# An audio tower on eight cores: row maxima sent from SBUF to SBUF, the expert value product in two column groups, two weight differences on VectorE

**Trace summary.** How to read it: one execution, slowest core, us unless ns; L and a number is a source line. 1 busy time by engine, 2 the same in 40 slices (tenths; PEclk the granted TensorE clock), 3 DMA queues, 4 the chain that set the end, 5 groups by cost and what they waited for, 6 DMA issues and landing times.

```text
span 173.2 us, 3313 instructions; the slowest of 8 cores (172.9 to 173.2 us)
## 1 busy us (share of the span) xinstructions
PE 159.0 (92%) x1171; PEld 112.5 (65%) x1171; DVE 112.8 (65%) x251; ACT 90.2 (52%) x149; POOL 51.1 (29%) x94
## 2 busy tenths in 40 slices
PE   7988799999989999998998999999999899899980
PEld 2545599898678757655654564644458675679970
DVE  5289662923694886798899857857145768968130
ACT  3178296048227722746645759877940235484420
POOL 7719438310379311022212105013040415300000
PEclk9999999999999999999999999999999999999999
DMA  4796640000000000000000000000000000000002
GB/s 108 189 276 135 192 90 0 2 0 0 4 2 0 4 0 4 4 9 3 0 7 3 3 7 0 0 9 0 6 0 0 0 0 2 4 0 4 0 0 67
DMA packets 6324, 4.90 MB, mean 28 GB/s; under 512 B 2879, under 2 KB 5992, under 8 KB 6309
## 3 DMA queue, kind: packets, MB, share of 16 engines
q1 hardware_dynamic: 5827, 4.48, 10.4%
q10 hardware_dynamic: 482, 0.21, 0.5%
HBM read 4.33 MB, written 0.36 MB: 27 GB/s over the span
## 4 chain that ended last, share of the span: by engine, by line
PE 71%; DVE 16%; POOL 4%; ACT 3%; issue 3%; POOLq 0%; DVEq 0%; ACTq 0%
PE ps L769 9%; PE ps L869 9%; PE ps L823 6%; PE ps L699 6%; PE ps L846 6%; PE ps L804 5%; PE ps L960 5%; PE ps L690 4%; PE ps L778 4%; DVE mpart L1248 3%; DVE cv L1189 3%; PE ps L949 3%; PE ps L711 2%; PE ps L792 2%; PE ps L727 2%
## 5 line engine op out<-in xcount | busy, mean ns | idle before, releaser
L1077 ACT ACTIVATE pt<-ps 125x750 f32<-125x750 f32 (+2 forms) x42 | 31.7, 797 | 12.6 <-PE ps L846 12.2
L1248 DVE TENSOR_REDUCE mpart<-ps 125x2 f32<-125x750 f32 (+2 forms) x30 | 27.2, 937 | 4.0 <-PE ps L823 2.7
L769 PE MATMUL ps<-hs,ws 128*128 128x376 f32 x108 | 20.4, 342 | 1.7 <-DVE hs L1200 1.1
L1534 POOL TENSOR_SCALAR_AFFINE_SELECT pt<-pt 125x500 f32<-125x500 f32 x16 | 10.1, 639 | 39.6 <-ACT pt L1077 39.6
L769 PEld LDWEIGHTS ps<-hs,ws 128*128 128x128 f32 x108 | 18.4, 188 | 3.5 <-DVE hs L1200 1.8
L823 PE MATMUL ps<-ks,qs 64*125 64x376 f32 (+2 forms) x108 | 17.8, 364 | 0.8 <-ACT pt L1077 0.3
L869 PE MATMUL ps<-pt,vaug 125*32 125x375 f32 (+2 forms) x216 | 17.5, 418 | 0.0
L846 PE MATMUL ps<-qs,ks 64*125 64x376 f32 (+2 forms) x108 | 15.9, 355 | 0.4 <-ACT pt L1077 0.3
L823 PEld LDWEIGHTS ps<-ks,qs 64*125 64x125 f32 x108 | 9.2, 181 | 8.5 <-issue 3.6
L846 PEld LDWEIGHTS ps<-qs,ks 64*125 64x125 f32 x108 | 8.6, 182 | 9.0 <-ACT pt L1077 3.5
L1248 DVE TENSOR_REDUCE m<-ps 125x2 f32<-125x750 f32 (+2 forms) x12 | 10.9, 934 | 4.2 <-PE ps L711 4.2
(11 more groups left out here) (217 smaller groups left out, 306.2 us busy)
## 6 DMA issues: line engine op xcount, KB each, us to landing
W<-w_dram SPq DMA_DIRECT2D x3, 384.0 KB, 8.3
R<-rows_dram SPq DMA_DIRECT2D x1, 626.5 KB
W<-w_dram SPq DMA_DIRECT2D x1, 432.0 KB, 9.8
W<-w_dram SPq DMA_DIRECT2D x1, 312.0 KB
W<-w_dram SPq DMA_DIRECT2D x1, 288.0 KB, 10.2
W<-w_dram SPq DMA_DIRECT2D x4, 72.0 KB
xT<-xt_dram SPq DMA_DIRECT2D x1, 282.8 KB, 4.1
xT<-xt_dram SPq DMA_DIRECT2D x1, 279.8 KB, 8.0
```

The source lines that it names most:

```text
L769: mm = nc.tensor.matmul(d[:, BANK * s:BANK * s + FCUT], gated(wsum[a], n)[:, k, 128 * s:128 * (s + 1)], hsum[low][:, k, u], start=(k == a ...
L1077: ins = nc.scalar.activation(heads_pt[:, n % PSLOTS, h:h + heads, a:HALF].rearrange("p (k o) c -> p o k c", o=2), ring(key)[0:P, :].rearra ...
L1248: ins = nc.vector.tensor_reduce(dst, ring(key)[0:P, :].rearrange("p (o k c) -> p o k c", o=2, k=pairs)[:, :, :, 0:n], AX.X, ALU.max)
L1534: ins = nc.gpsimd.affine_select(out=diag, in_=diag, compare_op=ALU.is_ge, fill=0.0, base=0, pattern=[[0, HG], [1, P]], channel_multiplier=-1)
```

**Old kernel.**

| what | before |
|---|---|
| time, median of 3 runs | 175.27 us (175.21 to 175.35) |
| profiled execution, its own time | 174.88 us |
| its span, slowest core | 173.2 us |
| PE busy | 159.0 us (92%) |
| DVE / ACT / POOL busy | 112.8 / 90.2 / 51.1 us |
| chain that ended last, by engine | PE 71%, DVE 16%, POOL 4%, ACT 3% |
| granted clock of PE | 9 of 10 or more in every slice |

**Task.**

```
h = tok(x)                                  # conv, gated product, normalization (4 x 750 x 192)
h = h + attn(layernorm(h))                  # 12 causal heads of 16
h = h + ffn(layernorm(h))

def ffn(x):                                 # E = 3 experts, HD = 64
    gate = softmax(relu(x @ Wg1 + bg1) @ Wg2 + bg2)
    top_w, top_i = top_k(gate, 2);  top_w = softmax(top_w)
    for e in range(3):
        ve = x @ Wv[e] + bv[e]              # expert 0: conv on q; expert 1: 4 further keys, masked off
        att = masked_softmax(q[e] @ k[e].T * HD ** -0.5, causal)
        ys[e] = att @ ve
    w_e = sum(one_hot(top_i, 3) * top_w)    # weight of each expert for each token, one of them 0
    return concat(ys[e] * w_e) @ Wp + bp
```

**Modification.** Three parts, a new merged order, and new places for the warming matmuls.

1. The maxima went from `mrow` to DRAM and from there to `qs`, a write and then two reads for each group and half. Now the rows of `mrow` are ordered by head, and four transfers go from `mrow` to `qs` directly.
2. In the expert value product the turned weights were the stationary operand and the values the moving one, with a column of ones for the sum. Now the values (64 columns) are the stationary operand, in two column groups: experts 0 and 1, or, for expert 2, even and odd key tiles. The result is already turned, so `o2` is gone. The sum comes from the exponential, and the weight of the expert is applied after the projection, on DVE.
3. The low part of the weights of the second and third gate block is computed on DVE instead of POOL.

```diff
-    m += [[("pf", e)] for e in EORDER]
-    return m + [[("o2", 1)], [("o2", 0), ("p2",), ("st",)]]
+    m += [[("pf", ALONE, j), ("p2", ALONE, j), ("p2", PAIR, j)] for j in range(TT)] + [[("pf", PAIR, j)] for j in range(TT)]
+    return m + [[("cf", ALONE)], [("cf", PAIR)], [("st",)]]
...
-WARMERS = {('xp', 1, 1, 0): 5, ('s1', 0, 1, 3, 0, 1): 2, ('yt', 1, 0): 1, ('s2', 0, 0, 0, 2): 1,
-           ('px', 1, 1): 1, ('s2', 1, 0, 2, 0): 1, ('s1', 1, 1, 5, 1, 0): 1, ('ot', 1): 1, ('yt', 2, 1): 1,
-           ('px', 2, 2): 1}
+WARMERS = {('xp', 1, 0, 0): 2, ('px', 1, 2): 5, ('s2', 0, 0, 0, 2): 1, ('s2', 0, 0, 1, 0): 1,
+           ('s2', 0, 0, 0, 0): 1, ('ot', 1): 1, ('sf', 1, 2): 1, ('px', 1, 1): 7}
...
                     sp.wait_ge(*done("mt", g, u))
-                    sp.dma_start(rowsd[g, u], mrow[:, g, u, :].bitcast(F32)).then_inc(rows_w[g][u], 16)
-                    sp.wait_ge(rows_w[g][u], 16)
-                    heads = rowsd[g, u].rearrange("(a n o t) c -> o a n (t c)", a=2, n=PAIRS, o=2)
-                    for o in range(2):
-                        sp.dma_start(qs[64 * o:64 * o + 2, PAIRS * g:PAIRS * (g + 1), FCUT * u:FCUT * u + HALF].bitcast(F32), heads[o]).then_inc(rows_r[g][u], 16)
+                    for k in range(HG):
+                        r, n = slice(64 * (k % 2), 64 * (k % 2) + 2), PAIRS * g + k // 2
+                        sp.dma_start(qs[r, n, FCUT * u:FCUT * u + HALF].bitcast(F32).rearrange("a (t c) -> a t c", t=TT),
+                                     mrow[2 * TT * k:2 * TT * (k + 1), g, u, :].bitcast(F32)).then_inc(rows_r[g][u], 16)
...
                 elif what == "pf":
-                    e = key[1]
-                    for j in range(TT):
-                        pe.wait_ge(*done("px", e, j))
-                        n = 2 * (j + 1)
-                        for i in range(n):
-                            mm = nc.tensor.matmul(d[0:P, 128 * j:128 * j + HD + 1], own_turned(e, j)[:, P * i:P * (i + 1)],
-                                                  v2[:, i, e, :], start=(i == 0), stop=(i == n - 1))
+                    _, g, j = key
+                    n = 2 * (j + 1)
+                    for e in (ALONE,) if g == ALONE else range(2):
+                        pe.wait_ge(*done("px", e, j))
+                    for i in range(n):
+                        for x in range(2):
+                            if g == ALONE and x != i % 2:
+                                continue
+                            e = ALONE if g == ALONE else x
+                            mm = nc.tensor.matmul(d[HD * x:HD * (x + 1), 0:P], v2[:, i, e, :], own_turned(e, j)[:, P * i:P * (i + 1)],
+                                                  start=(i == x if g == ALONE else i == 0), stop=(i >= n - 2 if g == ALONE else i == n - 1))
                 elif what == "p2":
-                    for k in sorted(range(NK), key=lambda k: at(("o2", k))):
-                        pe.wait_ge(*done("o2", k))
-                        last = at(("o2", k)) == NK
-                        for j in range(TT):
-                            mm = nc.tensor.matmul(d[0:P, BANK * j:BANK * j + D], yTf[:, k, P * j:P * (j + 1)], W[0:KH, k, O_WP:O_WP + D],
-                                                  start=not last, stop=last)
+                    _, g, j = key
+                    if g == ALONE:
+                        mm = nc.tensor.matmul(d[0:P, 0:D], yf[:, 1, j, :], wp[:, 1, :], start=True, stop=True)
+                    else:
+                        for x in range(2):
+                            r = slice(HD * x, HD * (x + 1))
+                            mm = nc.tensor.matmul(d[0:P, BANK * x:BANK * x + D], yf[r, 0, j, :], wp[r, 0, :], start=True, stop=True)
...
                     ins = nc.scalar.activation(own_pt(j), score_columns(ring(("sf", scores_of(e), j))[0:P], e, j), ACT.Exp,
-                                               bias=mf[:, j, e:e + 1])
+                                               bias=mf[:, j, e:e + 1], accum_out=sums[:, j, e:e + 1])
...
+                elif what == "pf":
+                    _, g, j = key
+                    act.wait_ge(*full(*key))
+                    ins = nc.scalar.activation(yf[:, int(g == ALONE), j, :], ring(key)[:, 0:P], ACT.Copy)
...
+                elif what == "ws" and key[1]:
+                    n = key[1]
+                    dve.wait_ge(*halfway(*key))
+                    ins = nc.vector.tensor_tensor(gated(wsum[1], n), gated(W3, n), gated(wsum[0], n), ALU.subtract)
...
+                elif what == "cf":
+                    then(nc.vector.reciprocal(wl[:, 0, :, c], sums[:, :, c]))
+                    ins = nc.vector.tensor_tensor(wl[:, 1, :, c], wl[:, 0, :, c], z[:, 10, :, c], ALU.mult)
+                elif what == "p2":
+                    if g == ALONE:
+                        ins = nc.vector.scalar_tensor_tensor(res[:, j, :], d[:, 0:D], wl[:, 1, j, ALONE:E], h1o[:, 1, j, :], ALU.mult, ALU.add)
+                    else:
+                        for x in range(2):
+                            ins = nc.vector.scalar_tensor_tensor(res[:, j, :], d[:, BANK * x:BANK * x + D], wl[:, 1, j, x:x + 1], res[:, j, :],
+                                                                 ALU.mult, ALU.add)
+                            if not x:
+                                then(ins)
...
-                elif what == "ws" and key[1]:
-
-                    n = key[1]
-                    pool.wait_ge(*halfway(*key))
-                    ins = nc.gpsimd.tensor_tensor(gated(wsum[1], n), gated(W3, n), gated(wsum[0], n), ALU.subtract)
```

More of the change, by code:

```diff
@@ L168 @@
 ORDER = merged(r"""
[L169 to L172, removed]
+    a2b2c2XaybAzdadbyYe2zAc2dZd2y2e2Af3AeBf2gzgzg3B2g2C2BCDCDBDg2CD2gE6j3EiEm2k2E!p2nl2nEon3HopH2p2n2Go2IohI
+    Lo2pJLJM2qLpqLWLqLW2MrMWqWLrLrLW2rL2KW3LNsWFMsMWsMW3M2KW3sM2O2W2NW3NOMWONWN2WO2WOWOt2NOW2tN2W2ON2P2W4PtN
+    WP2WL%P2WP2W2(3&(2PW2QW2&W(QWQ(x2Q2W2Q3WQ2WuW2MW3,W3,R3vR),w2V2+2*2+4T-2/2+U2./2-/#:.<.=#S#;:3;#2;#;>#2:
+    ;^?N@]$<2[>=>=_
 """)
 BANKS_OF = {"xe": 1, "xp": 2, "yp": TT, "nt": 2, "qk": 1, "tp": 2, "s1": 2, "s2": 2, "v": 2, "mt": 1, "yt": 1, "ot": 2, "p": 2, "n2": 2,
-            "fk": 1, "fq": 1, "vg": 2, "pf": 1, "o2": 1, "p2": TT}
+            "fk": 1, "fq": 1, "vg": 2, "pf": 1}
 def banks_of(key):
@@ L183, in banks_of @@
         return TT if key[1] else 2
+    if what == "p2":
+        return 1 + (key[1] == PAIR)
     if what == "sf" and key[1] == PAIR:
@@ L193, in in_ring @@
         return False
-    return key[0] in BANKS_OF or key[0] in ("sf", "px")
+    return key[0] in BANKS_OF or key[0] in ("sf", "px", "p2")
 def what_part(key):
@@ L225, in after_heads @@
         return key[2] > 0
-    return key[0] in ("pf", "o2", "p2") or key[0] in ("ot", "p", "n2", "fk", "vg") and key[-1] == 1
+    return key[0] in ("pf", "p2") or key[0] in ("ot", "p", "n2", "fk", "vg") and key[-1] == 1
 def banks_in_turn():
@@ L269, in kind @@
     return what
-FILLED_BY_TILE = ("p", "p2")
-DONE_BY_TILE = ("n1", "no", "p2")
+FILLED_BY_TILE = ("p",)
+DONE_BY_TILE = ("n1", "no")
 def tiles_by_act(key):
@@ L285 @@
 ACCUMULATED = [k for k in ORDER if k[0] == "ya"]
-WARMERS = {('xp', 1, 1, 0): 5, ('s1', 0, 1, 3, 0, 1): 2, ('yt', 1, 0): 1, ('s2', 0, 0, 0, 2): 1,
-           ('px', 1, 1): 1, ('s2', 1, 0, 2, 0): 1, ('s1', 1, 1, 5, 1, 0): 1, ('ot', 1): 1, ('yt', 2, 1): 1,
-           ('px', 2, 2): 1}
-EXPERTS = [k[1] for k in ORDER if k[0] == "pf"]
+WARMERS = {('xp', 1, 0, 0): 2, ('px', 1, 2): 5, ('s2', 0, 0, 0, 2): 1, ('s2', 0, 0, 1, 0): 1,
+           ('s2', 0, 0, 0, 0): 1, ('ot', 1): 1, ('sf', 1, 2): 1, ('px', 1, 1): 7}
+EXPERTS = EORDER
 GATED = [k for k in ORDER if k[0] == "xz"]
@@ L334, in sem @@
             return ctx.enter_context(nc.semaphore(name))
-        W = sb("W", [KH + 1, NK, W96])
+        W = sb("W", [KH + 1, NK, O_WP])
+        wp = sb("wp", [128, 2, D])
         Cc = sb("Cc", [128, COLS])
@@ L370, in audio_tower @@
         vaug = sb("vaug", [P, NT, H, VS])
-        m3 = sb("m3", [P, NG, 2, 2, HG * TT])
-        mpart = sb("mpart", [P, NG, 2, HG * TT])
-        mhi = sb("mhi", [P, NG, 2, HG * TT], F32R)
+        m3 = sb("m3", [P, NG, 2, HG, 2, TT])
+        mpart = sb("mpart", [P, NG, 2, HG, TT])
+        mhi = sb("mhi", [P, NG, 2, HG, TT], F32R)
         mrow = sb("mrow", [2 * HG * TT, NG, 2, P], F32R)
@@ L392, in audio_tower @@
         ysb = sb("ysb", [128, 2, HALF])
-        hn2, nT2, ynf, yTf, res = hn, nT, yna[:, 0:TT, :], yT[:, :, 0:TT * P], h0[:, 0:TT, :]
+        hn2, nT2, res = hn, nT, h0[:, 0:TT, :]
         h1o = y[:, :, :].rearrange("p (k j) d -> p k j d", k=2)
@@ L406, in audio_tower @@
         fcb = sb("fcb", [HD, 1])
-        v2 = sb("v2", [P, NT, E, HD + 1])
+        v2 = sb("v2", [P, NT, E, HD])
+        yf = sb("yf", [128, 2, TT, P])
+        sums = sb("sums", [P, TT, E])
         gt = sb("gt", [P, NT, GH])
@@ L413, in audio_tower @@
         mf = sb("mf", [P, TT, E])
-        wl = sb("wl", [P, E, 2, TT])
+        wl = sb("wl", [P, 2, TT, E])
```

(85 more changed lines are left out.)

9 lines of the change are left out of this document (removed).

**Predicted.** TensorE was taken to bound the kernel almost end to end. The tail was to end at 166.6 instead of 169.13 us, a 2.5 us gain, with perhaps 0.3 more from the order: 172.5 us, range 170.7 to 174.3.

**Effect.** Change in run time: +2.1%.

The changed kernel takes 179.03 us (178.64 to 179.08, four runs) against 175.29 us (175.21 to 175.35): a ratio of 1.0209, 95% interval 1.0191 to 1.0226. It is slower by 3.7 us where a gain of 2.8 us was forecast.

A forecast was written before the change was run, and what follows sets the result against it.

The forecast's parts named there:

- The rate of the product: Expert value product: 64-column operands in two column groups run side by side, about 1.3 us for 24 instructions instead of 2.57.
- What stands behind the last transposes: End of kernel: last product 1.3 us, its copy 0.4, a third of the projection 0.4, dependent passes about 1.3; ends at 166.6.
- The four dependent additions of the last two tiles: End of kernel: two dependent passes for each of the last two tiles, about 1.3 us.
- When the last exponential runs: Tail: ScalarE sets the pace; last exponential ends at 160.6, then transposes and copies, so the last product starts near 163.2.
- The new order: The new merged order of the work: may give 0.3 us more.
- The first stage: Early VectorE chain: weight differences add about 1.9 us, activation differences fall from 3.21 to near 1.6; net +0.3 us or nothing.
- The row maxima: Transfer of the maxima: no PE wait names it; the shorter route is worth 0 to 0.3 us.
- The rival that was named: Column groups don't overlap, end gains only about 1 us, VectorE's extra 1.9 us unrelieved: about 176.2 us; slower had 0.07.

**Why the prediction was wrong.**

The forecast was 172.5 us, with 0.07 for slower; measured were 179.03 us, 3.7 us above before.

**The main cause: the time taken out of TensorE was for the most part not on the path, and the change made two waits that cost more. In the first stage TensorE now idles for 1.8 us, after which the slowest cores ran at half the clock for about three microseconds; and the work was merged so that the last exponential starts 2.7 us later.** With the early gap filled by eight more warming matmuls, the kernel went from 179.03 to 177.46 us; with its tail merged anew as well, to 175.89.

That most of the saved time was not on the path, another run shows: the old kernel with every second key tile left out of its expert value product, nothing else changed, took 177.75 us instead of 175.36 on the same chip. Cores that kept a full clock came down by 1.4 us, to 171.6 us of span from 173.0, though 3.9 us of TensorE's work were gone; on the others the clock fell to 0.50 (1.2 of 2.4 GHz) behind 1.4 us of idle time, and they rose to as much as 176.0. The change shortens the product in the same stage, and meets the idle time with 12 warming matmuls. These keep the clock (1.000 on core 3) at a price: four transposes whose input was ready start at 158.0 us, where TensorE could have taken them at 156.4. With the 12 taken out, one core with a held clock was 1.2 us faster, the clock fell in the tail of the seven others, and the kernel took 179.2 us.

**The rate of the product: right.** The prediction said that 64-column operands in two column groups halve it, 1.3 us for 24 instructions. They took 1.44 us instead of 2.57. That the groups run side by side shows in the price of one instruction: 60 ns, where a transpose with as many moving columns (125) and no column groups takes 112 ns (six in 0.67 us). The Trainium skill, page "TensorEngine Tiling (Array Packing)", Performance Considerations, recommends this swap of the stationary and the moving operand together with two column tiles for a free dimension of 64; in this trace it made the product 1.8 times as fast.

**What stands behind the last transposes: this step failed.** The sum put one product of 24 instructions there, and 4.9 us (161.7 to 166.6) from the last transposes to the last addition to the output, instead of 6.4. But experts 1 and 0 are now multiplied as a pair, so the product of expert 1 cannot start before the transposes of expert 0, and those of tile 1 come last too. On a core with a full clock 48 instructions run behind the last transposes, 2.88 us, where before 24 took 2.57. With the projections and the additions this closing stretch took 7.0 us. The four dependent additions of the last two tiles cost 1.65 us where the forecast had 1.3.

**When the last exponential runs: this step failed.** The forecast kept it at 159.75 us. It started at 162.41: 1.1 us later because the last scores were later, and the rest because seven warming matmuls (1.62 us) stood ahead of four transposes that were ready, those held back the exponential of tile 1, and that one stood ahead of tile 2's. With the warming matmuls taken out it started at 161.23 on the core whose clock held. The diff showed 12 warming matmuls there against 2 before; the prediction took none of their time into the sum. One gain did come: the last transposes were done 2.4 us after the start of the last exponential instead of 3.0, as the shorter product was out of their way.

**The new order: this step failed.** It was put at a gain of 0.3 us without a reason. On core 3, whose clock was full, the changed kernel was level with the one before at the middle (the same group of 12 matmuls at 100.47 and 100.42 us) and 1.2 us behind when the last expert scores began (154.94 and 153.76). Which step of the order costs this stays open; no run varied the order there, and with the tail merged anew it was still there (155.01).

**The first stage: the sum was nearly right, its effect was not.** "Net +0.3 us or nothing" came out as +0.5 us on core 3 (the first statistics at 45.05 instead of 44.56 us), which was gone by the middle. What was left out is that the same work now leaves TensorE idle for 1.8 us in one piece. On two cores of the traced run the clock then stood at 0.50 for about three microseconds, and 48 matmuls took 10.02 instead of 8.49 us; in each of the other runs too at least one core took 176.8 us or more, at a mean clock of 0.99 or less. Eight more warming matmuls in that gap took the kernel from 179.03 to 177.46 us with the undisturbed cores unchanged at 174.9.

**The row maxima: no gain seen, 0 to 0.3 us forecast.** The four transfers of the first group keep the queue for 2.77 us, against 2.70 us for the write, the wait and the two reads. No engine waited for either. This part was not run by itself.

**The rival that was named was the wrong one.** It had column groups that don't overlap and an unrelieved VectorE, 176.2 us. Neither happened: an instruction of the product took 60 ns, and VectorE's two activation differences came down from 3.21 to 1.65 us. The time came from order and clock.

The account: of 3.7 us, about 1.6 is the clock behind the early gap (179.03 to 177.46), about 1.6 the order and the warming matmuls of the tail (177.46 to 175.89), and 0.6 to 0.7 remain (the ratio of 1.0042 is 0.7 us). The steps were run on different chips, so each is good to some tenths. In what remains the last expert scores start 1.2 us late and the last addition ends 1.85 us late (170.95 instead of 169.10 on core 3), of which all but 0.6 comes back behind it, where 3.9 us had passed before the end of the span and now 2.65. How the lateness divides between the order, the accumulator reads and the longer closing work was not settled. That the new form could beat the old one in a better order was not shown.

**What to carry to other kernels.**

Before counting a shorter TensorE stage as gain, ask what it had been covering: a stage that waits on a chain of exponentials turns the saving into idle time, and behind idle time of 1.4 to 1.8 us the clock stood at half on some of eight cores here, while the slowest core sets the time. Operands that are paired to share the array also share their latest input, so list what is then piled behind it. And read the warming matmuls of a diff as part of its cost: in a gap they are worth their time, ahead of work that is ready they block it.

**What the runs showed of the hardware.**

- TensorE can be slowed by being given less to do. On core 7 of the old kernel with half of its value product left out the clock fell behind 1.37 us of idle time, after TensorE had gone on, and stayed at 0.50 for more than 10 us to the end, although PE was then busy 1.65 to 2.00 us of every 2.00 (it is busy longer because it is slower). Cores 0 and 2 had the same 1.37 us and kept 1.00.
- The same gap did not touch every core: with 1.8 us of idle time cores 2 and 5 fell to 0.50 and core 3 kept 1.00. Looking at one core's trace would have missed either half of the loss.
- An exponential that also returns its sum comes as two instructions on ACT; the accumulator read lasts 0.19 to 0.21 us, once for each of the nine exponentials of the experts.
- A VectorE difference of 128x375 took 0.80 us in the kernel before ahead of GpSimd's weight differences and up to 2.18 us beside them (core 4): two together took 1.65 us with GpSimd's differences gone and 3.29 us with them back.
